# An attention and mixture-of-experts block: expert pieces copied one tile ahead of their difference, and the first K and Q products taken from staged fp32 weights

### Which function is being tuned?

```python
mod = (silu(c) @ wmod).reshape(4, 6, 1, 256)          # sa, ca, ga, sb, cb, gb
h = layernorm(x) * (1 + ca) + sa                      # x: 4 x 256 x 256
q, k, v = h @ Wq, h @ Wk, h @ Wv                      # 16 query heads, 4 KV heads, head size 128
q, k = rope(q), rope(k)
x = x + ga * (softmax(causal(q k^T / sqrt(128))) v) @ Wo
h = layernorm(x) * (1 + cb) + sb
shared = (silu(h @ sg.T) * (h @ su.T)) @ sd.T * sigmoid(h @ sgate.T)
w, ids = top_k(softmax(h @ gate_w.T), 4)              # 16 experts, inner size 176
experts = sum over a token's 4 experts e of w * (silu(h @ w1[e].T) * (h @ w3[e].T)) @ w2[e].T
out = x + gb * (shared + experts)
```

### What was edited?

In the tiles, ACT copies the piece of tile i+1 at the end of tile i, while DVE still takes the difference of the piece of tile i in tile i. Eight expert pieces instead of nine are split in the shared steps and nine instead of eight in tiles, in other tiles than before. Their first loads are spread between the row loads of tiles 1 to 3 instead of all coming after that of tile 2. At the start, the K product of the first KV head and the Q products of the first two units take the staged fp32 weights and the fp32 `hbuf` in one pass, without the split halves. The loads, splits and rope steps there are put in another order; the layer norm statistics of batches 1 to 3 move into the third unit of batch 0, and the low half of the first Q piece goes from POOL to DVE.

```diff
-        IN_ATTENTION, IN_SHARED = 3, 9
+        IN_ATTENTION, IN_SHARED = 3, 8
-        IN_TILE = (0, 1, 2, 4, 5, 6, 8, 9)
-        LOAD_AFTER = (2, 2, 2, 2) + tuple(t + 5 for t in IN_TILE[:-RAW])
+        IN_TILE = (0, 1, 2, 3, 5, 6, 7, 9, 10)
+        LOAD_AFTER = (1, 2, 2, 3) + tuple(t + 5 for t in IN_TILE[:-RAW])
-        BY_POOL = tuple([1] + list(range(SHARED_AT, EXPERTS_AT)))
+        BY_POOL = tuple(list(range(SHARED_AT, EXPERTS_AT)))
...
-            sp.dma_start(xs[:, 1:BATCH], x_v[:, 1:BATCH]).then_inc(in_x_rest, 16)
             for i in range(2, RAW):
                 sp.dma_start(raw_piece(i), splits[i][0]).then_inc(raw_in[i], 16)
             sp.dma_start(causal[:, :, :], ...).then_inc(in_causal, 16)
             sp.dma_start(wmod[1][:, :, :], wmod_v[:, :, 2 * HID:6 * HID]).then_inc(in_mod_rest, 16)
+            sp.dma_start(xs[:, 1:BATCH], x_v[:, 1:BATCH]).then_inc(in_x_rest, 16)
             sp.dma_start(gw_raw[:, :, :], ...).then_inc(in_gw, 16)
+            sp.wait_ge(k_ok, 1)
+            sp.wait_ge(q_ok, 2)
             for i in range(RAW, SPLITS):
...
+            def first_k():
+                pe.wait_ge(h_ok, 1)
+                pe.wait_ge(raw_in[0], 16)
+                for c in range(KC):
+                    mm = nc.tensor.matmul(misc[:, 0:SEQ], raw_piece(0)[:, c, 0:HD], hbuf[:, c, :], start=(c == 0), stop=(c == KC - 1))
+                mm.then_inc(k_ok, 1)
+            def first_q(p):
+                if p == 0:
+                    pe.wait_ge(raw_in[1], 16)
+                else:
+                    pe.wait_ge(q_cos, p)
+                for j in range(2):
+                    for c in range(KC):
+                        mm = nc.tensor.matmul(q_ps[:, j, :], raw_piece(1)[:, c, (2 * p + j) * HD:(2 * p + j + 1) * HD], hbuf[:, c, :],
+                                              start=(j == 0 and c == 0), stop=(c == KC - 1), skip_group_check=True)
+                mm.then_inc(q_ok, 1)
...
# PE at the start
             norm_transposes(0)
+            first_k()
+            first_q(0)
             pe.wait_ge(h_lo, 1)
             wait_split(pe, K_SPLIT)
-            project_k(0, 0)
-            wait_split(pe, Q_SPLIT[0])
-            project_q(0, 0)
             pe.wait_ge(k_cos, 1)
             project_k(0, 1)
-            project_q(0, 1)
-            pe.wait_ge(in_mod_rest, 16)
-            modulation(1, (3, 4), 0)
+            first_q(1)
             scores(0, 0)
             wait_split(pe, Q_SPLIT[1])
             project_q(0, 2)
+            pe.wait_ge(in_mod_rest, 16)
+            modulation(1, (3, 4), 0)
             modulation(1, (2, 5), 2)
...
# ACT at the start
             h_split(0, 0)
-            split_hi(2)
             rotate_k(0, 0)
             rotate_q(0, 0)
+            split_hi(2)
+            rotate_k(0, 1)
+            rotate_q(0, 1)
             split_hi(3)
-            rotate_q(0, 1)
-            rotate_k(0, 1)
             exps(0, 0)
...
# ACT before and in the tiles
                 split_hi(EXPERTS_AT + s - 4)
-            split_hi(EXPERTS_AT + 8)
             x_split(0)
             x_split(1)
+            split_hi(LAST_AT)
             expert_silu(0)
...
-                for piece in pieces_in_tile(i):
+                for piece in pieces_in_tile(i + 1):
                     split_hi(piece)
...
# DVE at the start
             h_rest(0, 0)
-            dve.wait_ge(in_ident, 16)
             nc.vector.memset(mask[:, 0:P], 0.0)
+            dve.wait_ge(in_rope, 32)
+            k_times_cos(0, 0)
+            q_times_cos(0, 0)
+            split_lo(1)
+            k_times_cos(0, 1)
+            split_lo(2)
+            q_times_cos(0, 1)
             dve.wait_ge(in_causal, 16)
             nc.vector.tensor_copy(mask[:, P:SEQ], causal[:, 0, :]).then_inc(consts, 1)
             dve.wait_ge(consts, 1)
-            dve.wait_ge(in_x_rest, 16)
-            norm_stats(1, slice(1, BATCH), [x_of(n) for n in range(1, BATCH)])
-            split_lo(2)
-            dve.wait_ge(in_rope, 32)
-            k_times_cos(0, 0)
-            q_times_cos(0, 0)
+            maxima(0, 0)
             split_lo(3)
-            q_times_cos(0, 1)
-            maxima(0, 0)
-            k_times_cos(0, 1)
             reciprocals(0, 0)
...
# DVE in batch 0, unit 2
                     if first and p == 2:
                         blanks()
+                        dve.wait_ge(in_x_rest, 16)
+                        norm_stats(1, slice(1, BATCH), [x_of(n) for n in range(1, BATCH)])
...
# DVE before the tiles
             split_lo(EXPERTS_AT + 7)
-            split_lo(EXPERTS_AT + 8)
             take_row(0)
...
# POOL: split_lo(1) goes, k_rope(0, 1) comes before q_rope(0, 1), power(1, ...) goes to unit 2 of batch 0
```

More of the change, by code:

```diff
@@ L1712, in _ @@
             power(0, slice(0, 1))
-            split_lo(1)
             pool.wait_ge(in_rope, 32)
@@ L1716, in _ @@
             q_rope(0, 0)
-            power(1, slice(1, BATCH))
+            k_rope(0, 1)
             q_rope(0, 1)
-            k_rope(0, 1)
             norm_probs(0, 0)
@@ L1740, in batch @@
                         q_rope(ab, ap)
+                    if first and p == 2:
+                        power(1, slice(1, BATCH))
                     if b >= 2 and p >= 1:
```

### Where does the old version spend its time?

How to read it: one execution, slowest core, us unless ns; L and a number is a source line. 1 busy time by engine, 2 the same in 40 slices (tenths; PEclk the granted TensorE clock), 3 DMA queues, 4 the chain that set the end, 5 groups by cost and what they waited for, 6 DMA issues and landing times. The chain is left out here.

```text
span 474.4 us, 9095 instructions
## 1 busy us (share of the span) xinstructions
PE 409.5 (86%) x2555; PEld 363.2 (77%) x2555; DVE 305.8 (64%) x1040; ACT 269.5 (57%) x759; POOL 300.1 (63%) x248
## 2 busy tenths in 40 slices
PE   3598799999988888999999999999788999999600
PEld 3596698889977676987878888878577999999500
DVE  4646675457857877766877644669776666666326
ACT  3356658768576546676557752642577555655300
POOL 2485677668756448886868973565355677777713
PEclk9899999999999999999999999999999999999955
DMA  8941089999910001000000332265687787886583
GB/s 250 375 166 31 1 280 345 341 338 339 340 63 24 0 23 35 14 24 26 25 1 25 110 104 89 90 205 162 164 196 131 128 131 129 135 125 110 68 241 124
DMA packets 55448, 65.30 MB, mean 138 GB/s; under 512 B 3560, under 2 KB 48744, under 8 KB 55400
## 3 DMA queue, kind: packets, MB, share of 16 engines
q1 hardware_dynamic: 47096, 54.04, 37.8%
q0 software_dynamic: 8304, 10.69, 14.1%
HBM read 29.09 MB, written 35.62 MB: 136 GB/s over the span
## 5 line engine op out<-in xcount | busy, mean ns | idle before, releaser
L1700 POOL DMA_INDIRECT sums<-out_of,ids x47 | 73.4, 1561 | 36.8 <-ACT out_of L1086 30.6
L1665 POOL TENSOR_TENSOR probs<-probs,rsum 128x768 f32<-128x768 f32 x32 | 47.0, 1470 | 66.0 <-DVE rsum L1224 65.9
L654 PE MATMUL bank<-w_all,xT 128*128 x282 | 56.8, 337 | 4.8 <-DVE xT L1421 3.7
L557 PE MATMUL bank<-wo,oT 128*128 128x256 f32 x256 | 60.8, 380 | 0.0
L481 PE MATMUL bank<-hT,wq 128*128 128x256 f32 x384 | 54.5, 293 | 0.1
L481 PEld LDWEIGHTS bank<-hT,wq 128*128 128x128 f32 x384 | 49.7, 196 | 1.6 <-DVE work L1198 0.8
L557 PEld LDWEIGHTS bank<-wo,oT 128*128 128x128 f32 x256 | 46.6, 190 | 5.5
L654 PEld LDWEIGHTS bank<-w_all,xT 128*128 128x128 f32 x282 | 44.2, 188 | 7.5 <-issue 7.4
L678 PE MATMUL bank<-w_all,aT 88*128 x282 | 45.2, 296 | 0.0
L1643 POOL TENSOR_TENSOR work<-work,sinT 128x512 f32<-128x512 f32 x32 | 44.4, 1388 | 0.0
L1648 POOL TENSOR_TENSOR qT<-work 128x512 f32<-128x512 f32 x32 | 42.6, 1332 | 2.5
(11 more groups left out here) (196 smaller groups left out, 967.8 us busy)
## 6 DMA issues: line engine op xcount, KB each, us to landing
x_rows<-blank SPq DMA_DIRECT2D x4, 4968.0 KB, 36.5
x_of_tile<-x_rows SPq DMA_DIRECT2D x47, 138.0 KB, 2.9
raw<-gate_up_dram SPq DMA_DIRECT2D x10, 512.0 KB
sums<-blank SPq DMA_DIRECT2D x3, 1152.0 KB, 8.0
summed<-sums SPq DMA_DIRECT2D x12, 256.0 KB, 5.3
raw<-down_dram SPq DMA_DIRECT2D x8, 352.0 KB
raw<-wq_dram SPq DMA_DIRECT2D x4, 512.0 KB
wo<-wo_dram SPq DMA_DIRECT2D x4, 512.0 KB, 9.9
```

Of the source, the lines that this page charges most:

```text
L557: mm = nc.tensor.matmul(y_ps[:, t, :], oT[:, j, t * P:(t + 1) * P], wo[:, 2 * p + j, :], start=(p == 0 and j == 0 and t == 0), stop=(p == ...
L654: mm = nc.tensor.matmul(gu_ps[t % 2], xT[:, t % 2, xsel, kc, :], w_gu[:, e, ws, kc, :, :].rearrange("p e g n -> p (e g) n"), start=(k == 0 ...
L1665: nc.gpsimd.tensor_tensor(e, e, by, ALU.mult).then_inc(norm_ok, 1)
L1700: nc.gpsimd.indirect_dma_start(sums_d[t % SUMS][:, :], bass.IndirectOffsetOnAxis(ids[:, t % IDS:t % IDS + 1], 0), out_of[:, t % 4, :], Non ...
```

### What were the times without the change?

| what | value |
|---|---|
| median time of 3 runs | 477.51 us |
| the profiled execution's own time | 476.24 us |
| its span in the trace | 474.4 us |
| PE busy | 409.5 us (86%) |
| DVE busy | 305.8 us (64%) |
| ACT busy | 269.5 us (57%) |
| POOL busy | 300.1 us (63%) |

### What was expected?

PE was taken as the limit over most of the span, with time to win only where it idles. 5.7 us at the start and 5.8 us in the tiles made 11.5 us, from 477.5 to 466.0 us (461.5 to 471.0).

### What happened to the run time?

The edit saved 1.3% of the run time.

The changed kernel takes 470.49 us (median of 6 runs, 468.57 to 472.10) against 475.76 us for the kernel before (6 runs, 474.91 to 478.21: the three given above and three more). The ratio is 0.9872 with a 95% interval of 0.9835 to 0.9909, so 5.3 us (the medians) to 6.1 us (the ratio) of 476 are saved. The forecast saving was 11.5 us.

The account below looks back on a forecast made before the run.

Parts of the forecast that it names:

- The tiles: Expert tiles after attention: 6.4 us lost between tiles 2 and 12; 5.8 us to be gained in all.
- The copy: In the tiles: ACT copying a tile ahead removes DVE's wait but not the difference; half the loss, 3.2 us, gained.
- The rows: In the tiles: the 2.1 us wait for tile rows goes, since they are queued ahead of the later pieces.
- Tile 0: First tile: the ninth split no longer delays it, 0.5 us gained.
- The start: Before the first scores: these come near 19.5 us, 6.5 us earlier; less 0.8 us for statistics, 5.7 us gained.
- an earlier K product: At the start: with fp32 operands the first K product begins some 2.3 us earlier.
- the steps behind it: At the start, after K: statistics and one split no longer precede the first rope products on DVE, about 4 us.
- the moved statistics: Layer norm statistics, now in a busy unit of batch 0: a cost of 0.8 us.
- The fp32 passes: At the start: cost no more, four fp32 products of 128 columns 0.69 us, six fp32r passes of 256 columns 1.65.
- The warning that the new start and the statistics could cancel each other: Slower side: statistics in batch 0 stall PE by as much as the start won; 480 us, chance of slower 0.02.
- ACT would become the limit of the tiles: Slower side, in tiles: ACT's copy before each next tile's row split makes it the limit; 480 us, slower 0.02.

### Why was the prediction right in direction and twice too large?

The change was to save 11.5 us, 5.7 us at the start and 5.8 us in the tiles, and so to take 466.0 us (461.5 to 471.0) where the kernel before took 477.5 us. It took 470.49 us against 475.76 us, a ratio of 0.9872 (0.9835 to 0.9909): 5.3 to 6.1 us less. That it lies inside the range is luck. The kernel before was 1.7 us faster in this measurement, and the same saving from 477.5 us would have ended at 471.4 to 472.2 us, above the range. The chances were too sure as well: they gave 0.95 to a gain of 2% or more and 0.03 to a smaller one, and it is 0.9 to 1.7%.

**The main cause of the gain is the tile part**, in which ACT copies a piece of expert weights one tile before DVE takes its difference. Put alone into the kernel before, it measured 0.9843 (0.9806 to 0.9880). The new start alone, with K and Q products from fp32 weights, measured 0.9968 (0.9924 to 1.0012), which isn't told apart from no gain.

**The tiles: right, and near in size.** The forecast gave 3.2 us to the copy, 2.1 us to rows that come earlier and 0.5 us to tile 0.

- The copy. DVE's 6.2 us of waiting for ACT's copies went to zero, and with them PE's wait for the split rows that DVE makes next: 3.7 us before, 0.5 us after. The gate-up products of tile 2 to tile 12 took 27.80 us before and 25.07 us after, 2.7 us less. With the copy put back into the tile of its difference and all else as changed, 6.0 us of DVE's waits and 3.5 us of PE's came back, and these tiles took 29.36 us; in five profiles with the copy a tile ahead they took 24.17 to 26.31 us. The whole time of that kernel, a ratio of 0.9893 (0.9817 to 0.9969), doesn't tell it from the whole change. In part DVE's wait turned into a new one that the forecast didn't have: 3.1 us for the rows of earlier tiles to be added to the sums in memory.
- The rows. The late rows of one early tile were put at 2.1 us; the step from tile 1 to tile 2 took 4.31 us before (338.07 to 342.38) and 1.87 us after. The waits for rows did not all go, though: a later tile waited 1.0 us. In the five profiles with the copy a tile ahead PE's waits for rows came to 0.3 to 2.3 us, against 2.5 us before, so this term isn't settled.
- Tile 0 gained 0.65 us, measured from the last attention unit, and 0.6 to 0.7 us in all six profiles with eight pieces in the shared steps.

After tile 12 the changed kernel took 0.7 us longer (77.30 us to the last eviction, 76.58 us before). That isn't the price of the ninth piece: with the tile part alone it was 76.45 us. Together the tiles gained 5.3 us in these two profiles, for 5.8 us forecast. Single profiles with the copy a tile ahead scatter by 3 us (104.43 to 107.65 us from the first gate-up product to the last eviction, 110.07 us before); on the mean of the five the gain is 4.3 us.

**The start: the step that failed.** The forecast put the first scores 6.5 us earlier (2.3 us from an earlier K product and about 4 us from the steps behind it) and took this, less 0.8 us for the moved statistics, for a lead of the whole kernel. They came 3.4 us earlier. Part of that is scatter in when the inputs land, so what follows is measured from the start of h, the normed input, which lay between 10.28 and 12.14 us in eight profiles.

- The fp32 passes were priced too low. The K product did begin 2.3 us earlier (1.06 us after h, 3.34 us before). But the forecast said that the passes cost no more, and the first K and Q products took 2.07 and 2.90 us, the split ones before 1.65 and 2.23 us, so the Q product ended only 1.2 us earlier. The price came from four fp32 products of 128 columns, which ran later and took 0.69 us; the K product has four of 256 columns. Later in the kernel before, four of that shape took 1.03 us, still half of what the first K product took. From the end of the Q product to the first scores 3.5 us were gained. That makes 4.7 us at the first scores with the whole change, and 4.0 to 5.4 us over all profiles.
- The lead shrank on the way to the first product with V: 2.2 to 3.5 us were left at the second scores, 1.1 to 2.6 us at the first product with V. The second scores stood behind POOL's second rope, which ended at 28.43 us, and behind 32 modulation products, of which 16 had stood ahead of the first scores before. With these products moved elsewhere PE simply waited 2.49 us for POOL, and the first product with V came no earlier after h (26.90 against 26.85 us). So the rope chain on POOL was the next limit, close behind the one that was removed.
- Two steps of that chain were drawn out while DVE was making a difference of weights: 1.71 and 2.13 us, against 0.72 and 1.28 us before; DVE's differences took 1.95 and 1.74 us, alone 1.22 us. Such overlap the Trainium skill describes in "SBUF — State Buffer", section "SBUF: two separate sides", as one pair of ports held by either DVE or GpSimd; the trace agrees in direction, with both operations drawn out side by side. No run took the overlap away. In the first rope it made no difference between the kernels: before, the multiplication was drawn out (2.26 us), now the addition (2.12 us), and the two steps took 3.53 and 3.39 us.
- In three of the five profiles with the changed order of PE's instructions, the first V product then ran at a granted clock of 0.50 or partly so, the lower of TensorE's two levels (1.2 GHz), and took 2.88 to 3.12 us; in the other two it took 1.74 us at 1.00. With 1.74 us the lead at the first product with V was 1.3 and 1.9 us from the start of the trace and 2.2 to 2.6 us from h.
- The moved statistics were put at 0.8 us. At the sixth unit they cost 1.25 us: from the first unit's product with V to the sixth's the kernel took 41.00 us before, 42.24 us with the change and 40.97 us with the statistics put back to the end of the start.

So the start wins 1.1 to 2.6 us and gives 1.25 us back by the sixth unit. The last unit's product with V came 270.0 to 273.2 us after h in the six profiles with the new start and 272.2 and 272.4 us after it in the two with the old one: what is left of the lead isn't told apart from scatter between executions.

The warning that the new start and the statistics could cancel each other was therefore near the mark. That ACT would become the limit of the tiles was not: the tiles took less time in every profile that held the tile part.

### What carries over to other kernels?

A lead gained at the first step of a pipeline is only worth what is left of it at the first stage that stays busy, so the forecast has to be made there, with the next chain behind the removed one (here POOL's rope) worked out as well. Take the price of an operation from rows of the same shape at the same place. Work that is moved from an idle stretch into a busy stage isn't free: here 2.8 us of statistics on DVE held PE up by 1.25 us. Where one engine waits for another's half of the same job in each round of a loop, doing the first half a round ahead pays, but less than the wait it removes (here 2.7 us for 6.2 us), and it can wake another wait. Compare starts of two traces from a common event, not from zero, and a saving with the kernel before of the same measurement.

### What did the runs show of the hardware?

- The landing of the first weights differs between executions. ACT's first copy, which waits for the first 512 KB of weights, began between 7.54 and 9.64 us in eight profiles, without order by kernel. h began 2.50 to 2.74 us behind it in all eight, and so moved by up to 1.9 us.
- The same order of PE's instructions ran at a granted clock of 1.00 in one execution and of 0.50 in another: a product that took 1.74 us in two profiles took 2.88, 3.04 and 3.12 us in three others. The Trainium skill's page "TensorE: Matmul & The Clock Gate", part "The HAM clock gate", says of the slow products at a kernel's start that one kernel shows different numbers of them from run to run. Here the clock of the same instructions differed between executions some 30 us into the trace.
- Four fp32 rows of 128x256 took 2.07 us in the first K product and eight took 1.99 us some 7 us later, although the column of the granted clock shows 1.00 for both stretches. In the kernel before, the split K product took 1.65 us at 13.95 us, with 1.00 in that column, and again 1.65 us at 20.69 us, with 0.50. So early in these traces durations are the better witness.
